# A hybrid transformer block on one core: the q, k, v and beta streams apart, tokens stored by (step in block, block), and two more tasks on GpSimd

**Profiler page.** How to read it: one execution, slowest core, us unless ns; L and a number is a source line. 1 busy time by engine, 2 the same in 40 slices (tenths; PEclk the granted TensorE clock), 3 DMA queues, 4 the chain that set the end, 5 groups by cost and what they waited for, 6 DMA issues and landing times.

```text
span 920.6 us, 17645 instructions
## 1 busy us (share of the span) xinstructions
PE 679.8 (74%) x5488; PEld 540.0 (59%) x5488; DVE 597.1 (65%) x1698; ACT 481.9 (52%) x1270; POOL 478.0 (52%) x550
## 2 busy tenths in 40 slices
PE   5644558989888977778867976795777977782766
PEld 4422437767777756666555744674666757562755
DVE  4679898899999999887564644573554814160324
ACT  4974487979797965385353522443351603430422
POOL 2049996989898989576143033305242243314060
PEclk9876678999999999889797877787887958695997
DMA  5330404040403030102322242234242424242521
GB/s 187 83 75 9 106 12 107 12 118 13 117 11 106 11 106 12 58 1 78 110 78 81 73 130 76 84 95 122 63 137 79 135 66 137 72 136 71 156 52 41
DMA packets 106769, 74.02 MB, mean 80 GB/s; under 512 B 44993, under 2 KB 94657, under 8 KB 106433
## 3 DMA queue, kind: packets, MB, share of 16 engines
q1 hardware_dynamic: 102080, 63.58, 24.2%
q0 software_dynamic: 4608, 9.45, 3.6%
HBM read 45.47 MB, written 27.53 MB: 79 GB/s over the span
## 4 chain that ended last, share of the span: by engine, by line
PE 31%; another core or an unknown queue 9%; issue 7%; ACT 5%; DVE 3%; DMA 1%; SPq 1%; POOL 1%; DVEq 0%; ACTq 0%; POOLq 0%
PE bank L2134 6%; PE bank L2113 5%; PE bank L2006 4%; PE bank L2037 4%; ACT prod_mem L1310 2%; PE bank L1868 1%; PE bank L2043 1%; PE bank L2104 1%; PE bank L2162 1%; ACT wv L1350 1%; PE bank L1840 1%; PE bank L2057 1%; DMA hid<-in_w 1%; PE bank L1989 1%
## 5 line engine op out<-in xcount | busy, mean ns | idle before, releaser
L1840 PE MATMUL bank<-w,hid 128*128 128x128 f32 x768 | 103.8, 293 | 24.3 <-DVE y_even L2726 13.0
L1840 PEld LDWEIGHTS bank<-w,hid 128*128 128x128 f32 x768 | 99.0, 207 | 34.4 <-ACT hid L1178 10.8
L2134 PE MATMUL bank<-w,wv 128*128 x448 | 73.9, 313 | 45.7 <-ACT wv L1350 20.7
L887 POOL TENSOR_TENSOR oq_mem<-hist_mem,q_t 128x384 f32<-128x384 f32 (+1 forms) x96 | 101.5, 1095 | 0.0
L2986 DVE TENSOR_TENSOR hist_mem<-bank,causal 128x1024 f32<-128x1024 f32 x32 | 39.1, 1222 | 89.1 <-remote 38.1
L2134 PEld LDWEIGHTS bank<-w,wv 128*128 128x128 f32 x448 | 63.7, 218 | 56.1 <-issue 55.5
L1178 ACT ACTIVATE hid<-bank 128x512 f32<-128x512 f32 x112 | 62.4, 595 | 51.7 <-PE bank L1820 32.3
L970 POOL DMA_INDIRECT qkv<-s_ys,back_at x32 | 30.3, 947 | 91.1 <-issue 49.6
L955 POOL DMA_INDIRECT s_xs<-xf,row_at x40 | 38.7, 966 | 70.7 <-DVE row_at L3053 42.2
L945 POOL TENSOR_TENSOR x_in<-x_b,bo_rows 128x512 f32<-128x512 f32 x8 | 10.2, 1274 | 113.9 <-DVE oq_mem L3019 28.0
L1343 ACT COPY sig<-bank 128x256 f32<-128x256 f32 x56 | 20.8, 374 | 91.0 <-PE bank L2104 39.8
(11 more groups left out here) (303 smaller groups left out, 1881.3 us busy)
## 6 DMA issues: line engine op xcount, KB each, us to landing
hid<-in_w SPq DMA_DIRECT2D x72, 128.0 KB
s_qkv<-qkv SPq DMA_DIRECT2D x24, 256.0 KB, 3.4
pin<-s_xs SPq DMA_DIRECT2D x76, 64.0 KB
pin<-s_qkv SPq DMA_DIRECT2D x16, 256.0 KB, 2.9
kk<-in_w SPq DMA_DIRECT2D x30, 128.0 KB
s_ys<-q_p SPq DMA_DIRECT2D x28, 128.0 KB
s_ys<-q_t SPq DMA_DIRECT2D x28, 128.0 KB
s_xs<-zeros SPq DMA_DIRECT2D x40, 64.0 KB
```

Of the source, the lines that this page charges most:

```text
L887: tt(oq[:, :, j, :, 0:HD], s_at, bc(turned[:, n, j], 2, HD), ALU.mult).then_inc(o_part, 1)
L1840: last = nc.tensor.matmul(bank[:, y_bank(e, wide), tokens], hid[:, e % 2, f, tokens], w2[:, e, f], start=(f == 0), stop=(f == FC - 1))
L2134: last = nc.tensor.matmul(bank[:, XB, D * h:D * (h + 1)], hid_tile[p % 2][:, at:at + TILE], w2[:, bass.ds(experts[p][h], 1), f].rearrange( ...
```

**Old kernel.**

- time, median of 3 runs (range): 919.8 us (918.63 to 920.01)
- profiled execution, its own time and its span: 922.29 us, 920.6 us
- busy share of the span: PE, DVE, ACT, POOL: 74%, 65%, 52%, 52%
- busy in the stretch 200 to 250 us: PE, DVE, ACT, POOL: 44.84, 46.42, 44.48, 46.28 us of 50
- granted TensorE clock in that stretch: 1.00
- start of the first GpSimd operation of a step (L834), three steps: 196.71, 243.47, 289.89 us
- GpSimd's small output terms of 48 elements (L884, L890), each: 291, 305 ns
- GpSimd's operations on 512 elements in order (L834, L902), each: 1,281, 1,292 ns

**Reference program.**

```python
x = x + attn_a(layernorm(x))      # convolution of 4 taps, silu, l2 norms, delta rule, 16 heads of 8
x = x + ffn(layernorm(x))         # 8 experts, top 2
x = x + attn_b(layernorm(x))      # linear attention
x = x + ffn(layernorm(x))
# x is (8, 512, 128) float32; the delta rule of attn_a, for each token t:
v_new = (v_t - k_t @ S) * beta_t
S = S + outer(k_t, v_new)
o_t = q_t @ S
```

**Modification.** It has these parts, all in the first half of the kernel:

- q, k, v and beta each have their own semaphores for storing and loading (`qkv_stored` and `kv_loaded` go), and SyncE stores v and beta, loads them, and stores and loads k and q apart; a load of v or beta waits for the products of the chunk before (`pre`) and no longer for `staged` and `qk_products`. VectorE forms k before q.
- The tokens of a chunk are stored by (step in block, block), j then n, where they were by (block, step in block). TensorE's projection reads its moving operand in that order; the views of `pin`, `q_p` and `wv` follow.
- GpSimd's small operations are joined: three query products become two, and of four small output terms of a group there are two.
- A second fold on GpSimd adds output terms 4 and 5 to 6 and 7 of each row, so that `delta_sum` on VectorE reads 3 of 9 elements, not 5.
- The low part of the experts' input (`moe_split`) moves from VectorE, between blocks 13 and 14, to GpSimd, ahead of its third group of outputs.
- Several semaphores are merged with others, with the same waits.

```diff
+            def k_out(c):
+                sp.wait_ge(qk_ready, 2 * c + 1)
+                store_qkv(c, 1, k_stored)
+            def v_out(c, first=False):
+                sp.wait_ge(silu_ready, 3 * c + (2 if first else 3))
+                store_qkv(c, 2, v_stored)
+            def k_in(c):
+                sp.wait_ge(k_stored, 16 * (c + 1))
+                if c:
+                    sp.wait_ge(staged, 6 * c)
+                    sp.wait_ge(qk_products, 2 * c)
+                sp.dma_start(pin[:, 0].rearrange("p d t -> p (d t)"),
+                             s_qkv[c, 1].rearrange("b (h d) t -> (b h) (d t)", h=H)).then_inc(k_loaded, 16)
+            def v_in(c):
+                sp.wait_ge(v_stored, 16 * (c + 1))
+                if c:
+                    sp.wait_ge(pre, PRE_OPS * (c - 1) + BS + 1)
+                sp.dma_start(pin[:, 1].rearrange("p d t -> p (d t)"),
+                             s_qkv[c, 2].rearrange("b (h d) t -> (b h) (d t)", h=H)).then_inc(v_loaded, 16)
...
             for i in range(NCH - 1):
-                if ahead:
-                    pairs_in(i + 1)
+                k_in(i + 1)
...
-                if ahead:
-                    q_in(i + 1)
+                q_in(i + 1)
                 if prep:
-                    pairs_out(i + 2)
+                    v_out(i + 2)
+                    beta_out(i + 2)
+                    v_in(i + 2)
+                    beta_in(i + 2)
+                    k_out(i + 2)
+                    q_out(i + 2)
...
-            by_step = wv[:].rearrange("p f (n j) -> p f j n", j=BS)
-            k_step = pin[:, 0].rearrange("p d (n j) -> p d j n", j=BS)
-            q_step = q_p[:].rearrange("p d (n j) -> p d j n", j=BS)
+            by_step = wv[:].rearrange("p f (j n) -> p f j n", j=BS)
+            k_step = pin[:, 0].rearrange("p d (j n) -> p d j n", j=BS)
+            q_step = q_p[:].rearrange("p d (j n) -> p d j n", j=BS)
...
-                pool.wait_ge(kv_loaded, 16 * 3 * (c + 1))
+                pool.wait_ge(k_loaded, 16 * (c + 1))
+                pool.wait_ge(beta_loaded, 16 * (c + 1))
...
+                pool.wait_ge(v_loaded, 16 * (c + 1))
                 tt(values, pin[:, 1], bc(beta_p[:], 1, HD), ALU.mult).then_inc(pre, 1)
...
-                tt(qk[:, :, 0], q_step[:, :, 0], k_step[:, :, 0], ALU.mult).then_inc(qk_products, 1)
-                tt(qk[:, :, 1:3], bc(q_step[:, :, 1], 2, 2), k_step[:, :, 2:4], ALU.mult).then_inc(qk_products, 1)
-                tt(qk[:, :, 3], q_step[:, :, 2], k_step[:, :, 3], ALU.mult).then_inc(qk_products, 1)
+                tt(qk[:, :, 0:2], q_step[:, :, 0:2], k_step[:, :, 0::2], ALU.mult).then_inc(qk_products, 1)
+                tt(qk[:, :, 2:4], q_step[:, :, 1:3], bc(k_step[:, :, 3], 2, 2), ALU.mult).then_inc(qk_products, 1)
...
-                for i in range(2):
-                    tt(later[:, i], u[:, n, :, 2 + i], bc(qdot[:, 1 + i, n], 2, HD), ALU.mult).then_inc(o_part, 1)
+                tt(later, u[:, n, :, 2:4].rearrange("p n m i -> p i n m"), bc(qdot[:, 1:3, n], 3, HD), ALU.mult).then_inc(o_part, 1)
...
+                pool.wait_ge(o_part, at + GROUP_OPS - 1)
+                tt(rows[:, :, 3 * HD // 4:HD], rows[:, :, HD // 2:3 * HD // 4], rows[:, :, 3 * HD // 4:HD], ALU.add).then_inc(o_part, 1)
...
+            def moe_split(n):
+                pool.wait_ge(xT_ready, n + 1)
+                tt(xT_l[:], xfT[:], xT_h[:].bitcast(F32), ALU.subtract).then_inc(xT_rest, 1)
...
                 if moe:
                     moe_add(n, 5)
+                if out and ahead:
+                    moe_split(i - 1)
                 delta_outputs(i, 2)
...
-                nc.scalar.activation(nw[late].rearrange("p n a d j -> p (n a) d j"),
-                                     wv[:, 0:HD, t].rearrange("p d (x j) -> p x d j", j=2), ACT.Copy, scale=-1.0).then_inc(staged, 1)
+                for a in range(BS // 2):
+                    last = nc.scalar.activation(nw[late][:, :, a], steps[:, a, n, 0:HD], ACT.Copy, scale=-1.0)
+                last.then_inc(staged, 1)
...
-                    last = nc.tensor.matmul(out_bank, wt[:, k], x[:, :, times], start=(p == 0), stop=(p == len(passes) - 1))
+                    last = nc.tensor.matmul(out_bank, wt[:, k], x[:, :, times].rearrange("p b (n j) -> p b j n", j=BS),
+                                            start=(p == 0), stop=(p == len(passes) - 1))
...
                 dve.wait_ge(norm_ready, c + 1)
+                tt(qkv[:, 1], qkv[:, 1], bank[:, KB, :], ALU.mult).then_inc(qk_ready, 1)
                 stt(qkv[:, 0], qkv[:, 0], QSCALE, bank[:, QB, :], ALU.mult, ALU.mult).then_inc(qk_ready, 1)
-                tt(qkv[:, 1], qkv[:, 1], bank[:, KB, :], ALU.mult).then_inc(qk_ready, 1)
...
-                        "p (t m d) -> p t m d", m=HD, d=HD + 1)[:, :, :, HD // 2:], AX_X, ALU.add).then_inc(o_summed, 1)
+                        "p (t m d) -> p t m d", m=HD, d=HD + 1)[:, :, :, 3 * HD // 4:], AX_X, ALU.add).then_inc(o_summed, 1)
...
-                elif at == (13, 0):
-                    if out and dense:
-                        moe_split(o, bank[:, MB, :])
```

More of the change, by code:

```diff
@@ L301, in build @@
                 for g in range(len(GROUPS))]
-        go, w_loaded, taps_ready = sem("go"), sem("w_loaded"), sem("taps_ready")
+        go, w_loaded = sem("go"), sem("w_loaded")
         pool_ready = sem("pool_ready")
@@ L323, in build @@
         norm_log, norm_ready, qk_ready = sem("norm_log"), sem("norm_ready"), sem("qk_ready")
-        qkv_stored, kv_loaded, q_loaded = sem("qkv_stored"), sem("kv_loaded"), sem("q_loaded")
+        q_stored, k_stored, v_stored, beta_stored = sem("q_stored"), sem("k_stored"), sem("v_stored"), sem("beta_stored")
+        q_loaded, k_loaded, v_loaded, beta_loaded = sem("q_loaded"), sem("k_loaded"), sem("v_loaded"), sem("beta_loaded")
         pre, kdot_ready, q_turned = sem("pre"), sem("kdot_ready"), sem("q_turned")
@@ L377, in build @@
         PRE_OPS = 2 + (BS - 1) + 2 * (BS - 1)
-        GROUP_OPS = BS + 6
+        GROUP_OPS = BS + 5
         NG = len(O_GROUPS)
@@ L440, in first_in @@
[L440 to L451, removed]
@@ L453, in pairs_out @@
-            def pairs_out(c):
-                one, two, three = held(sp, c + 1), held(sp, 2 * (c + 1)), held(sp, 3 * (c + 1))
-                sp.wait_ge(go, 1)
[L457 to L483, removed]
+            def store_qkv(c, z, stored):
+                sp.dma_start(s_qkv[c, z].rearrange("b p t -> p b t"),
+                             qkv[:, z, :].rearrange("p (b t) -> p b t", b=B)).then_inc(stored, 16)
+            def q_out(c):
+                sp.wait_ge(qk_ready, 2 * (c + 1))
+                store_qkv(c, 0, q_stored)
@@ new lines, in k_out, with beta_out @@
+            def k_out(c):
[4 more added lines that the diff above has]
+                store_qkv(c, 2, v_stored)
+            def beta_out(c):
+                sp.wait_ge(beta_ready, c + 1)
+                sp.dma_start(s_beta[c].rearrange("b h t -> h b t"),
+                             beta_T[:].rearrange("h (b t) -> h b t", b=B)).then_inc(beta_stored, 16)
@@ L484, in q_in, with beta_in @@
+            def beta_in(c):
+                sp.wait_ge(beta_stored, 16 * (c + 1))
+                if c:
+                    sp.wait_ge(pre, PRE_OPS * (c - 1) + BS + 1)
+                sp.dma_start(beta_p[:], s_beta[c].rearrange("b h t -> (b h) t")).then_inc(beta_loaded, 16)
+            def q_in(c):
+                last, matched = held(sp, c), held(sp, 2 * c)
+                sp.wait_ge(go, 1)
+                sp.wait_ge(q_stored, 16 * (c + 1))
                 if due(last):
@@ L556, in _ @@
                 sp.dma_start(dst, src).then_inc(w_loaded, 16)
-            first_out()
+            v_out(0, first=True)
+            beta_out(0)
             first_x(2)
-            first_in()
-            first_q_out()
-            q_in(0)
-            pairs_out(1)
+            v_in(0)
+            beta_in(0)
+            k_out(0)
+            k_in(0)
+            q_out(0)
+            q_in(0)
+            v_out(1, first=True)
+            beta_out(1)
+            k_out(1)
+            q_out(1)
+            v_in(1)
+            beta_in(1)
             load_x(3)
             for i in range(NCH - 1):
-                ahead, prep, far, o = i + 1 < NCH, i + 2 < NCH, i + 4 < NCH, i - 1
-                if ahead:
-                    pairs_in(i + 1)
+                prep, far, o = i + 2 < NCH, i + 4 < NCH, i - 1
+                k_in(i + 1)
                 if i >= 3:
@@ L588, in _ @@
             heads_load(NCH - 1)
-            sp.wait_ge(qkv_stored, 16 * 4 * NCH)
+            sp.wait_ge(v_stored, 16 * NCH)
             sp.dma_start(qkv[:, 2], d["x"][NCH - 1]).then_inc(xr_loaded, 16)
@@ L807, in _ @@
             pool.wait_ge(pool_ready, POOL_ALL)
-            nc.gpsimd.memset(every[:], 1.0).then_inc(consts, 1)
-            nc.gpsimd.memset(zeros[:], 0.0).then_inc(consts, 1)
+            nc.gpsimd.memset(every[:], 1.0).then_inc(pool_ready, 1)
```

(100 more changed lines are left out.)

26 lines of the change are left out of this document (6 added, 20 removed).

**Estimate beforehand.** GpSimd and VectorE were taken to bound the recurrent steps: 2.6 us shorter, 0.8 us given back, leaving 1.8 us over six steps, 11 us. With about 2 us at the start, the sum was 907 us, between 893 and 925.

**Effect.** Change in run time: +5.1%.

The kernel takes 963.62 us (median of 10 runs, 961.51 to 967.26) where the kernel before takes 918.77 us in the same comparison (913.66 to 921.99): a ratio of 1.0507, 95% interval 1.048 to 1.0534. It is slower by 45 us. The profiled execution has a span of 960.5 us.

The account below looks back on a forecast made before the run.

Parts of the forecast that it names:

- TensorE's strided read: Recurrent stage, convolution matmuls: moving operand read at a stride of four; named as a risk, with no term in the sum.
- The rival: TensorE's 39 convolution matmuls a step cost half more, 42 us become 50, time 940 us; chance of slower 0.23.
- GpSimd and VectorE as what bounds a step: Middle recurrent steps, 46.8 and 46.4 us: both engines nearly full, so the longer of their two loops sets the step.
- 1.4 us saved on GpSimd: GpSimd's work a step: cheaper key, solve and query products and fewer operations, less second fold and split; some 1.4 us.
- 1.8 us on VectorE: VectorE's work a step: sums reading 3 of 9 elements, about 1.1 us less, and the split's 0.69 us gone.
- the waits between them: GpSimd's 14.5 us in five steps for pair loads, VectorE's 4.2 us for key products; separate streams remove most of both.
- 2.6 us a step: Recurrent stage: how much the GpSimd and VectorE loop can shorten, before the 0.8 us given back.
- The given-back term: Split late in GpSimd's order, so TensorE's first expert product of the next step waits for it: 0.8 us a step.

**Why the prediction was wrong.**

**The main cause.** The forecast was 907 us and the kernel took 963.62 us, because TensorE's moving operand is now read at a stride of four elements. A convolution product of 512 columns has a pitch of 0.46 us instead of 0.24 us at the high clock, 39 of them in a step. The stride added alone to the kernel before costs 4.2% (962.93 beside 923.34 us). The change with only these reads put back takes 929.24 us beside the same 923.34 us, so 39 of its 45 us are gone. With the three passes of a tap read in three ways, a product took 0.44 us at a stride of two elements, 0.47 us at four, and 0.27 us in runs of 16 at stride one: it is the stride that costs, not the short runs.

**The step that failed: TensorE's strided read, put at nothing.** The sum that gave 907 us has no term for it. The prediction named it only as the strongest way to the other side, with half more a product, 8 us a step and 940 us, and gave all of slower 0.23. The mechanism was the right one. That its size on TensorE came out too, 0.22 us a product and 8.6 us a step, was luck: half more was taken of durations of 0.40 to 0.44 us, which overlap, and the pitch that counts nearly doubled, from 0.24 to 0.46 us. What was short is what of it reaches the time. The rival let TensorE's work grow from 42 to 50 us and counted the 3.5 us by which it passed the old step, 21 us in six steps. Added alone, the stride cost 0.3 and 1.6 us in the first two of these steps, 4.1 us in the third and 6.7 us in each of the last three, 26 us in all. And the rival left out the start, where the projections of two chunks stand in front of everything: with the stride alone the recurrence began 11.4 us later, and in the whole change 10.4 us. No row of the trace before shows that operand read at a stride, so the chance of 0.23 was a guess.

On strides the Trainium skill (SBUF - State Buffer, "Door 1: The DMA port swizzle") says that consecutive accesses to one 16-byte line run at full bandwidth, that an access that crosses to a new line pays, and that four fp32 elements are how far one can stride for free. The runs here differ on what is free, and decide: TensorE paid nearly as much at a stride of two elements, with two on a line (0.44 us a product), as at four, with a new line for each (0.47 us), beside 0.27 us in runs of 16 at stride one.

**The step that failed: GpSimd and VectorE as what bounds a step.** The prediction took the two fullest engines for the limit and turned 1.4 us saved on GpSimd and 1.8 us on VectorE, with the waits between them, into 2.6 us a step. With contiguous reads those savings were there (1.1 and 1.7 us) and the step still grew from 46.42 to 49.09 us. Between 200 and 250 us of the kernel before all four engines were 89% to 93% busy. VectorE does the key sums at a fixed place in its order, in the sixth of its 16 blocks (block 5). In the kernel before it came there only 0.4 to 0.9 us ahead of the keys in the middle steps, so of GpSimd's wait of about 2 us for the loads earlier keys could save VectorE no more than that. Waits from 150 to 345 us (waiter, releaser, total us, times, longest), of the kernel before:

```profile
POOL wv_part L852 <- DVE kdot L2599: 2.5, 5, 0.5
```

With the change and contiguous reads the keys are early, GpSimd waits 3.35 to 4.13 us a step for VectorE's key sums, and VectorE waits for TensorE and ScalarE, 18.9 us in all where all its waits came to 7.2 us before:

```profile
POOL wv_part L860 <- DVE kdot L2615: 14.2, 4, 4.1
...
DVE logit L2658 <- PE bank L1824: 7.6, 4, 1.9
```

So what GpSimd saved became its own idle time.

**A term that was left out: ScalarE.** The staging copies take 1.7 us more in a step, as two instructions on other strides. ScalarE and TensorE wait on each other through the whole step, and ScalarE has next to no slack: such copies cut into quarters in the otherwise unchanged kernel before (1.6 us a step) gave steps of 48.75 us and 5.4 us in all, while 0.5 us a step gave 46.87 us and no difference in time that could be measured. The remaining 6 us of the change with contiguous reads are of that size; that ScalarE alone is their cause is not shown. Its copies moved out of TensorE's wait, with the clock then at 1.00, left 928.8 us and steps of 48.40 us; with the split (the low part of the experts' input) back on VectorE as well it was 925.79 us, no longer apart from the kernel before (ratio 0.9998, 0.9962 to 1.0034).

Where these 6 us lie stays open as well. In the profiled executions, one of each kernel, the last product of the recurrence starts at 416.22 us before the change and at 422.92 us with the change and contiguous reads. With the split back on VectorE it starts at 415.44 us, with the late copies at 417.54 us, with both at 415.42 us; yet these three have spans of 930.5, 932.3 and 929.1 us against 920.6 us. There the loss falls behind the recurrence, in a part whose code the change touches only in counts of semaphores and which took 502 to 515 us in the kernels here. These kernels take the tokens of a chunk in another order, so that part works on other values; whether this matters is not shown.

VectorE's sums over 192 rows fell from 1,147 to 754 ns, and all its sums by 1.05 us a step (forecast 1.1). GpSimd's waits for the loads went, as forecast, from 14.5 us in five steps to 2.2 us in four. The given-back term, the split's late place on GpSimd, was sized at 0.8 us a step: with contiguous reads, the split put back on VectorE did not change the time (929.99 beside 929.24 us). Without the new token order, where GpSimd has 4.0 us more to do, TensorE waits up to 3.9 us for it, and the kernel takes 940.86 us beside 925.21 us.

**What to carry to other kernels.**

Where a change alters the order in which an operand is read, price it on every engine that reads or writes it: what one engine gains by unit strides another pays for, and the engine that pays here does it 39 times a step. Take a matmul's cost from the distance between starts, not from its duration. Where four engines are near 90% busy, no engine's savings are a gain until the trace shows that the others wait for it.

**What the runs showed of the hardware.**

At a stride of four the product takes the same at both levels of TensorE's clock. The low level is 1.2 GHz, a granted clock of 0.50, and the high one 2.4 GHz, 1.00. In the stretch from 106 to 110 us of the kernel after, and in that from 246 to 249 us, PE has the same pitch of 0.46 us:

```profile
106.00:110.00 4.00, 3.34 (x7) 0.50 0.07 27
...
108.18 0.64 PE L1767 MATMUL bank<-xnT_h,wtap_h 128*128 128x512 f32 x1
108.64 0.64 PE L1767 MATMUL bank<-xnT_l,wtap_h 128*128 128x512 f32 x1
109.10 0.64 PE L1767 MATMUL bank<-xnT_h,wtap_l 128*128 128x512 f32 x1
```

The contiguous product of the kernel before takes 0.43 us at the low level (100 to 104 us) and 0.24 us at the high one. A strided read thus costs 7% at the low clock and takes away nearly all that the high one gives.

ScalarE pays for strides too: 128 elements of the staged keys take 0.39 us in the new order and 0.28 us in the old one, and the copy of `pin` over 256 elements 0.60 us instead of 0.36 us.
